# Weight and x copies of two units grouped ahead of their two combines, with x copied four units ahead

## What was changed

VectorE's loop goes over pairs: weight copy and x copy of one unit, the same of the next, a word load, then both combines. Weights stay six units ahead (ring of 8 for 7), x is copied four units ahead (ring of 6 for 7). On TensorE each unit waits for its own copies and its own gelu, where one wait stood for a pair, and waits on gelu, on the combines and on the transposed copies are added in front of `up`, `down` and `turn`.

```diff
--- before.py
+++ after.py
@@ -33,11 +33,12 @@
 B2C = W2C + HC * P
 WCOLS = B2C + P
 XR = 24
-WR = 7
+WR = 8
 HR = 4
 XN = 4
 ABSENT = -1000.0
-XS = 7
+XA = 4
+XS = 6
 TF = 128
 FIELD = TF * E
 WORD_MAX = ((E - 1) * TF + NT) * FIELD + NT * E + E - 1
@@ -1070,15 +1071,20 @@
             words = [load_word(j) for j in range(AHEAD // 2 + 1)]
             for n in range(AHEAD):
                 copy_weights(n, expert_in(words[n // 2], n % 2))
-            for n in range(AHEAD):
+            for n in range(XA):
                 copy_x(n, words[n // 2])
-            for n in range(NU):
-                if n + AHEAD < NU:
-                    copy_weights(n + AHEAD, expert_in(words[(n + AHEAD) // 2], n % 2))
-                    copy_x(n + AHEAD, words[(n + AHEAD) // 2])
-                if n % 2 == 0 and n + 2 + AHEAD < NU:
-                    words.append(load_word((n + 2 + AHEAD) // 2))
-                combine(n, words[n // 2])
+            for j in range((NU + 1) // 2):
+                n = 2 * j
+                for k in range(2):
+                    if n + k + AHEAD < NU:
+                        copy_weights(n + k + AHEAD, expert_in(words[j + AHEAD // 2], k))
+                    if n + k + XA < NU:
+                        copy_x(n + k + XA, words[j + XA // 2])
+                if n + 2 + AHEAD < NU:
+                    words.append(load_word(j + 1 + AHEAD // 2))
+                for k in range(2):
+                    if n + k < NU:
+                        combine(n + k, words[j])
 
         @block.tensor
         def _(pe):
@@ -1228,19 +1234,20 @@
             experts_bf = experts[:, :, :].bitcast(BF16)
 
             def turn(q):
-
                 pe.wait_ge(xn_ready, q + 1)
-                if 2 <= q < 5:
+                if q >= 2:
                     pe.wait_ge(xnT_ready, q - 1)
                 nc.tensor.transpose(q_ps[:, (q % 2) * 512:(q % 2) * 512 + P], xn[:, q % XN, :], ident[:, :]).then_inc(xnT_done, 1)
 
             def unit_copies(n):
-                return AHEAD + n + 1 if n < AHEAD else 2 * n + 2
+                if n < XA:
+                    return AHEAD + n + 1
+                return n + 1 + min(n - XA + 1 + AHEAD, NU)
 
             def up(n):
-
-                if n % 2 == 0:
-                    pe.wait_ge(unit_ready, unit_copies(pair_end(n) - 1))
+                pe.wait_ge(unit_ready, unit_copies(n))
+                if n >= 6:
+                    pe.wait_ge(hid_ready, pair_end(n - 6))
                 for c in range(HC):
                     last = nc.tensor.matmul(of_unit(wh_ps, n, HC * P)[:, c * P:(c + 1) * P], unit_w[:, n % WR, c * P:(c + 1) * P],
                                             unit_x[:, n % XS, :], start=True, stop=True)
@@ -1252,13 +1259,11 @@
 
             def down(n, word):
                 e = expert_in(word, n % 2)
-
-                if n % 2 == 0:
-                    pe.wait_ge(hid_ready, pair_end(n))
+                pe.wait_ge(hid_ready, n + 1)
                 if n == 0:
                     pe.wait_ge(b2_step, 6)
                     pe.wait_ge(experts_loaded, 48)
-                if n >= 6 and n % 2 == 0 and n + 2 >= NU:
+                if n >= 6:
                     pe.wait_ge(o_added, pair_end(n - 6))
                 b2_rows = experts_bf[0:65, bass.ds(e, 1), 2 * B2C + 1:2 * WCOLS:2]
                 nc.tensor.matmul(of_unit(at_ps, n, P), ones_bf[0:65, 0:P], b2_rows, start=True, stop=False)
```

## What the kernel has to compute

```python
def step(acc, params):                       # over the 8 experts
    w1, bb1, w2, bb2, we = params
    h = gelu(xf @ w1 + bb1)                  # xf: 8192 tokens x 128, w1: 128 x 256
    y = h @ w2 + bb2                         # w2: 256 x 128
    return acc + we[:, None] * y, None       # we: weight of this expert, 0 outside a token's top 2

x = x + gnn(layernorm(x), adj, W, a)         # 64 graphs of 128 nodes: projection, masked softmax, attention
x = x + ffn(layernorm(x), gate_w, gate_b, W1, b1, W2, b2)   # top-2 router, then step over the experts
```

## Where the time went without the edit

| | before |
|---|---|
| median time | 375.91 us |
| profiled execution, its own time | 376.52 us |
| its span | 374.7 us |
| TensorE matmul busy | 289.1 us (77%) |
| VectorE busy | 251.7 us (67%) |
| ScalarE busy | 213.9 us (57%) |
| GpSimd busy | 225.4 us (60%) |
| granted TensorE clock, mean | 0.844 of full |

### Profiler output for the unedited kernel

How to read it: one execution, slowest core, us unless ns; L and a number is a source line. 1 busy time by engine, 2 the same in 40 slices (tenths; PEclk the granted TensorE clock), 3 DMA queues, 4 the chain that set the end, 5 groups by cost and what they waited for, 6 DMA issues and landing times.

```text
span 374.7 us, 8432 instructions
## 1 busy us (share of the span) xinstructions
PE 289.1 (77%) x2109; PEld 258.8 (69%) x2117; DVE 251.7 (67%) x1117; ACT 213.9 (57%) x670; POOL 225.4 (60%) x249
## 2 busy tenths in 40 slices
PE   7387868979879496121038999999999999999990
PEld 4256657758667276011027999999999999999990
DVE  4133987897976959867933666676677667676650
ACT  3237276755757523000017888888888888855550
POOL 4810330228676584787767750677777777777772
PEclk9859698896896866855556999999999999999996
DMA  7960401361301111111112210111221121111110
GB/s 201 312 169 2 114 0 31 84 161 47 103 30 40 39 46 39 47 46 53 53 39 56 62 47 3 47 52 56 59 57 55 53 61 53 56 55 49 56 54 21
DMA packets 26708, 24.43 MB, mean 65 GB/s; under 512 B 3987, under 2 KB 23587, under 8 KB 26662
## 3 DMA queue, kind: packets, MB, share of 16 engines
q0 software_dynamic: 6144, 13.32, 11.3%
q1 hardware_dynamic: 20518, 10.58, 10.8%
HBM read 15.14 MB, written 8.75 MB: 64 GB/s over the span
## 4 chain that ended last, share of the span: by engine, by line
PE 50%; POOL 22%; DVE 11%; issue 9%; ACT 2%; DMA 2%; POOLq 0%; DVEq 0%; ACTq 0%
PE at_ps L1266 20%; PE wh_ps L1245 18%; POOL sorted_rows L362 14%; POOL rstd L371 4%; PE at_ps L1264 2%; PE wh_ps L1127 2%; DVE rows L642 2%; PE q_ps L1235 2%; DVE bn L662 1%; DVE bn L670 1%; ACT wh L443 1%; DMA xnT<-in_x 1%; DVE lrelu L615 1%; POOL rows L392 1%; POOL out_x L398 1%
## 5 line engine op out<-in xcount | busy, mean ns | idle before, releaser
L549 ACT ACTIVATE hid<-wh_ps,unit_w 128x128 f32<-128x128 f32 x310 | 88.7, 369 | 29.3 <-PE wh_ps L1245 29.2
L1266 PE MATMUL at_ps<-experts,hid 128*128 x620 | 94.5, 287 | 0.0
L1064 DVE SCALAR_TENSOR_TENSOR rows<-at_ps,rows 128x128 f32 x155 | 54.4, 351 | 50.4 <-PE at_ps L1266 25.5
L362 POOL DMA_INDIRECT sorted_rows<-rows,pos x64 | 65.4, 1022 | 35.4 <-DVE pos L809 18.1
L1245 PE MATMUL wh_ps<-unit_x,unit_w 128*128 128x128 f32 x620 | 84.5, 280 | 0.5 <-DVE unit_x L1055 0.5
L1266 PEld LDWEIGHTS at_ps<-experts,hid 128*128 128x128 f32 x620 | 81.9, 193 | 1.9
L398 POOL DMA_INDIRECT out_x<-rows x64 | 62.7, 979 | 32.6 <-DVE rows L1064 21.1
L1245 PEld LDWEIGHTS wh_ps<-unit_x,unit_w 128*128 128x128 f32 x620 | 77.0, 195 | 1.3 <-DVE unit_x L1055 0.9
L392 POOL DMA_INDIRECT rows<-sorted_rows,row_of x64 | 61.6, 963 | 20.8 <-issue 17.4
L1046 DVE COPY unit_w<-experts 128x258 f32 x155 | 47.8, 311 | 2.4 <-issue 2.4
L558 ACT ACTIVATE xn<-rows 128x128 f32<-128x128 f32 x64 | 31.0, 484 | 26.5 <-DMA rows<-sorted_rows,row_of 26.4
(11 more groups left out here) (190 smaller groups left out, 420.8 us busy)
## 6 DMA issues: line engine op xcount, KB each, us to landing
xnT<-in_x SPq DMA_DIRECT2D x8, 512.0 KB, 4.6
adj_sb<-in_adj SPq DMA_DIRECT2D x8, 512.0 KB, 5.4
experts<-in_L_ffn_W SPq DMA_DIRECT2D x1, 1024.0 KB, 6.6
experts<-in_L_ffn_W SPq DMA_DIRECT2D x2, 512.0 KB, 8.1
sorted_rows<-rows,pos POOLq DMA_INDIRECT x64, 2.4
rows<-sorted_rows,row_of POOLq DMA_INDIRECT x64, 2.5
out_x<-rows POOLq DMA_INDIRECT x64, 2.3
w_raw<-in_L_gnn_W SPq DMA_DIRECT2D x1, 64.0 KB, 3.4
```

Of the source, the lines that this page charges most:

```text
L362: nc.gpsimd.indirect_dma_start(out=sorted_rows, out_offset=bass.IndirectOffsetOnAxis(ap=pos[:, t:t + 1], axis=0), in_=rows[:, t + 1, 0:ROW ...
L549: last = nc.scalar.activation(hid[:, n % HR, c, :], of_unit(wh_ps, n, HC * P)[:, c * P:(c + 1) * P], ACT.Gelu, bias=unit_w[:, n % WR, B1 + ...
L1064: nc.vector.scalar_tensor_tensor(out=o, in0=of_unit(at_ps, n, P), scalar=rows_flat[:, bass.ds(at + e + CW, 1)], in1=o, op0=ALU.mult, op1=A ...
L1266: last = nc.tensor.matmul(of_unit(at_ps, n, P), hid[:, n % HR, c, :], experts[:, bass.ds(e, 1), W2C + c * P:W2C + (c + 1) * P], start=Fals ...
```

## Measured

New time over old: 1.0655, so slower.

The changed kernel takes 401.9 us (median of four runs, 401.37 to 402.27); the kernel before takes 376.22 us (median of four, 375.56 to 380.66). That is 25.7 us slower. The ratio of the means is 1.0655, with a 95% interval of 1.057 to 1.074; that of the medians is 1.068, since one of the four runs before took 380.66 us. The prediction was 399 us, with a range of 388 to 405.

A forecast was written before the change was run, and what follows sets the result against it. The prediction took TensorE's 2.10 us a pair as the bound before, and VectorE's new loop of 2.42 us after; about 0.32 us over some 74 pairs adds 24 us to 376 us, forecast as 399 us, range 388 to 405.

The forecast's parts named there:

- What bounds the stage: Unit stage before the change: TensorE sets the pace at 2.10 us a pair, VectorE's loop nearly as long at 2.04 us.
- its count of records: TensorE, 260 to 290 us: 271 matmul records in 30 us, 19 a pair, making a pair 2.10 us.
- the 0.06 us of the prediction's sum: Kernel before: the difference between TensorE's 2.10 us a pair and VectorE's loop of 2.04 us.
- The new loop: VectorE after the change: steps from start to start sum to 2.42 us a pair, against TensorE's 2.10 us.
- from the first x copy to the second weight copy: One step of VectorE's new loop, about 0.26 us, taken as equal to the step from combine to weight copy.
- The step from weight copy to x copy: Step of VectorE's new loop, counted twice a pair at 0.20 us each.
- Added waits on TensorE: Waits added to TensorE's queue: already met when reached, so counted as 0 us.
- The lead of the x copies: VectorE's x copies: six units ahead hid them from TensorE; four ahead and behind both combines, VectorE's loop becomes TensorE's.
- Why the second combine is late: VectorE: the second combine computes addresses only after the first finishes; start to start 0.76 us, 0.41 us of it idle.
- The size: Whole unit stage: about 0.32 us a pair over some 74 pairs, 24 us slower, giving 399 us.

## Review

### Why the prediction was right, and where it was not

**The cause.** A pair is two units, and a combine is the operation with which VectorE adds a unit's weighted result to the rows. The change puts VectorE's two combines of a pair side by side. The second waits for the first to finish, and part of its address arithmetic starts only behind that wait, so 0.41 us a pair is idle between them. Before, a weight copy and an x copy stood there and hid the wait; now they take time of their own. VectorE's loop grew to 2.41 us a pair, past TensorE's 2.12 us, and VectorE became the engine that sets the pace: 0.33 us over 77 steps is 25.2 us, beside a measured loss of 25.7. With this grouping alone, x still copied six units ahead and TensorE's waits as before, the kernel took 402.1 us. With, besides, the load of the next word moved between the two combines, where it runs while the sequencer would only wait for the first, it took 376.7 us.

**What bounds the stage.** The prediction took TensorE at 2.10 us a pair, by its count of records, and VectorE's loop at 2.04 us although VectorE was busy only 21 us in 30. That reading held: VectorE's busy share was the wrong thing to look at. From transpose to transpose TensorE takes 2.12 us, so the 2.10 was low by 1%. VectorE's loop in the kernel before is 2.05 to 2.08 us in most pairs and 2.40 us or more in 9 of 63, and both engines come to 2.12 us on average. So there was even less to spare than the 0.06 us of the prediction's sum: the longer pairs used it up.

**The new loop.** The prediction's sum was 2.42 us. A quiet pair takes 2.41 us, and the mean from 215 to 385 us is 2.46, as 8 of 68 pairs take 2.76 us or more. Within the sum one term was too large: from the first x copy to the second weight copy the prediction took 0.26 us, and it is 0.20. The step from weight copy to x copy, which comes twice, was taken as 0.20. It is mostly 0.20 to 0.22 and 0.24 on average, since now and then it is some 0.3 us longer. In part the misses cancel, which is luck.

**Added waits on TensorE, counted as 0.** With them alone the kernel took 376.0 us. That held.

**The lead of the x copies.** This step failed. The prediction had VectorE's loop reach TensorE because x was copied four units ahead instead of six. With six ahead the grouped kernel was as slow (402.1 against 401.9 us): a lead absorbs single delays, not a loop that is longer in every pair. And the lead counts where the prediction gave it nothing. With the word load between the two combines the kernel took 389.0 us at four units of lead, with TensorE's added waits, and 376.7 at six without them. With the copies put back between the combines and four units of lead it took 459.7 us, since an x copy then stood behind a combine that waited for the very pair of matmuls after which TensorE needed it.

**Why the second combine is late.** The prediction said that it computes its addresses only after the wait. With the addresses computed ahead of the wait the gap was 0.24 us and the time 388.2 us; so that is shown for 0.17 of the 0.41 us. What the other 0.24 us is stays open. The Trainium skill ("Perfetto Trace Analysis", section "Sequencer Loop") says that engine instructions are pushed into a queue and wait there, while control instructions are carried out in the sequencer's own code. That the arithmetic placed ahead of the wait ran while the first combine was under way (0.17 us less idle) agrees with that; no run here shows the queue.

**The size.** The prediction's own terms give 375.9 plus 0.32 times 74, which is 399.6 us, and it said 399. The measured 401.9 us is 2.3 us more. A step grew by 0.33 us over 77 steps, 25.2 us where the sum had 23.7. That is 1.5 us; the rest is within what the start of the unit stage varies from trace to trace.

### What to carry to other kernels

Where an engine addresses by registers, measure its loop from start to start of the same instruction, and not its busy time alone: here an engine that was 70% busy had next to no time to spare. Operations that wait for each other on one engine should have something independent between them, if only a register load: moving one load there took the grouped kernel, with x copied six units ahead, from 402.1 to 376.7 us. Before two loops on two engines are coupled more closely, look at which copy stands behind which wait: in these runs a lead hid single delays, but neither a longer loop nor a copy that stood behind the wait it was meant to run ahead of.

### What the runs showed of the hardware that I had not expected

- The idle time behind a wait on VectorE's own last result was not the same everywhere. With addresses from registers it was 0.41 us, with part of them computed ahead 0.24 us, and where the addresses are fixed, as in the two steps that build the table of words in the kernel after (the second waits for the first), 0.03 us. Those two are small, on one partition, so the comparison with the combines isn't a clean one:

```profile
192.62 0.23 DVE L1038 COPY odd_units<-wh_ps 1x80 f32<-1x80 f32 x1 [2.25 <-PE wh_ps L1230]
192.88 0.23 DVE L1040 SCALAR_TENSOR_TENSOR table<-wh_ps,odd_units 1x80 int32<-1x80 f32 x1
```

- VectorE's stream of steps isn't even: in all the traces the step from weight copy to x copy, mostly 0.20 to 0.22 us, takes 0.5 to 0.6 us now and then (over 0.4 us in 9 of 138 between 215 and 385 us of the kernel after), as here. What these steps wait for stays open.

```profile
278.31 0.29 DVE L1047 COPY unit_w<-experts 128x258 f32 x1
278.89 0.23 DVE L1056 COPY unit_x<-xnT 128x128 f32 x1 [0.28 <-issue]
```
